# Second attention's opening turns: rows modulated ahead of the rotations, first keys transposed ahead of the second tile's products

## The diff under test

While no scores are made (`s is None`, the first three turns), VectorE joins and normalises the next rows ahead of the bias additions of the current tile's products, GpSimd modulates them ahead of the query rotation instead of between the query and key rotations, and in the third turn TensorE transposes the first tile's keys ahead of the second tile's query and key/value products instead of behind them. All other turns keep their order. No instruction is added or removed.

```diff
 # GpSimd, turn()
                         nc.gpsimd.tensor_tensor(r1[:, 1:2], ..., ALU.pow).then_inc(rstd, 1)
+                    if s is None and y is not None:
+                        modulate(y)
                     if p is not None:
...
                         rotate(p, slice(0, NHEAD), 0, NHEAD).then_inc(roped_q, 1)
...
-                    if y is not None:
-                        pool.wait_ge(xhat, y + 1)
-                        st.did(mul(h, h, mod[:, 1, 1]))
-                        st.settle()
-                        nc.gpsimd.tensor_tensor(h, h, mod[:, 1, 0], ALU.add).then_inc(h_done, 1)
+                    if s is not None and y is not None:
+                        modulate(y)          # the same five lines
 # TensorE, turn()
                         turn_probs(a, 0)
+                    if f is not None and s is None:
+                        turn_keys(f, w)
                     if p is not None:
                         pe.wait_ge(hT_out, p + 1)
...
                         scores(s, 3)
-                    if f is not None:
-                        pe.wait_ge(kx_done, f + 1)
-                        pe.wait_ge(q_in, f + 1)
-                        if w is not None:
-                            pe.wait_ge(x_out, w + 1)
-                        for c in range(NKV1):
-                            mm = nc.tensor.transpose(ba[:, c * P:(c + 1) * P], kx[:, c]..., ident[:])
-                        mm.then_inc(kT_mm, 1)
+                    if f is not None and s is not None:
+                        turn_keys(f, w)      # the same seven lines
 # VectorE, turn()
+                    if s is None and y is not None:
+                        join_rows(y)
+                        statistics(y)
                     if f == 0:
                         meta_values()
...
                         nc.vector.tensor_copy(kx[:], ...).then_inc(kx_done, 1)
-                    if y is not None:
+                    if s is not None and y is not None:
                         join_rows(y)
                         statistics(y)
+                    if s is None and y is not None:
+                        normalise(y)
                     if p is not None:
                         dve.wait_ge(q_mm, p + 1)
...
-                    if y is not None:
-                        dve.wait_ge(rstd, y + 1)
-                        dve.wait_ge(stats, y + 1)
-                        if y:
-                            dve.wait_ge(hT_mm, y)
-                        nc.vector.tensor_scalar(h, x_res[:, y], ..., ALU.subtract, ALU.mult).then_inc(xhat, 1)
+                    if s is not None and y is not None:
+                        normalise(y)         # the same five lines
```

More of the change, by code:

```diff
@@ L1549, in rotate, with modulate @@
                     return nc.gpsimd.tensor_tensor(x, x, rot[:, rows], ALU.add)
+                def modulate(y):
+                    pool.wait_ge(xhat, y + 1)
+                    st.did(mul(h, h, mod[:, 1, 1]))
+                    st.settle()
+                    nc.gpsimd.tensor_tensor(h, h, mod[:, 1, 0], ALU.add).then_inc(h_done, 1)
                 st.did(nc.gpsimd.memset(kT[:], 0.0))
@@ L1674, in turn_probs, with turn_keys @@
                         mm.then_inc(pT_mm, 1)
+                def turn_keys(f, w):
+                    pe.wait_ge(kx_done, f + 1)
+                    pe.wait_ge(q_in, f + 1)
+                    if w is not None:
+                        pe.wait_ge(x_out, w + 1)
+                    for c in range(NKV1):
+                        mm = nc.tensor.transpose(ba[:, c * P:(c + 1) * P], kx[:, c].rearrange("p r d -> p (r d)"), ident[:])
+                    mm.then_inc(kT_mm, 1)
                 def turn(y, p, f, s, a, w, z):
@@ L1745, in turn @@
                         scores(s, 3)
-                    if f is not None:
-                        pe.wait_ge(kx_done, f + 1)
-                        pe.wait_ge(q_in, f + 1)
-                        if w is not None:
-                            pe.wait_ge(x_out, w + 1)
-                        for c in range(NKV1):
-                            mm = nc.tensor.transpose(ba[:, c * P:(c + 1) * P], kx[:, c].rearrange("p r d -> p (r d)"), ident[:])
-                        mm.then_inc(kT_mm, 1)
+                    if f is not None and s is not None:
+                        turn_keys(f, w)
                     if a is not None:
@@ L1832, in statistics, with normalise @@
                     nc.vector.tensor_scalar(st1[:, 7:8], st1[:, 7:8], EPS, None, ALU.add).then_inc(stats, 1)
+                def normalise(y):
+                    dve.wait_ge(rstd, y + 1)
+                    dve.wait_ge(stats, y + 1)
+                    if y:
+                        dve.wait_ge(hT_mm, y)
+                    nc.vector.tensor_scalar(h, x_res[:, y], st1[:, 6:7], r1[:, 1:2], ALU.subtract, ALU.mult).then_inc(xhat, 1)
                 def z_statistics(i):
@@ L1894, in turn @@
                         maxima(s, 1)
-                    if y is not None:
-                        dve.wait_ge(rstd, y + 1)
-                        dve.wait_ge(stats, y + 1)
-                        if y:
-                            dve.wait_ge(hT_mm, y)
-                        nc.vector.tensor_scalar(h, x_res[:, y], st1[:, 6:7], r1[:, 1:2], ALU.subtract, ALU.mult).then_inc(xhat, 1)
+                    if s is not None and y is not None:
+                        normalise(y)
                     for i in z:
```

## The computation

```python
h = _layernorm(x) * (1 + ca) + sa
q = (h @ Wq + bq)                     # 16 heads of 32
k, v = split(h @ Wkv + bkv)           # 4 key/value heads of 32
q, k = apply_rope(q, pos), apply_rope(k, pos)
# chunks of 128 queries; keys: the first 16 rows and a causal window of 128
attn = softmax(where(allowed, q @ k.T / sqrt(32), -inf))
x = x + ga * ((attn @ v) @ Wo + bo)
```

## The kernel as it stood

| | |
|---|---|
| median of 3 runs | 2155.86 us (2152.45 to 2158.63) |
| profiled execution, own time | 2150.72 us |
| profiled execution, span | 2148.9 us |
| mean granted TensorE clock | 0.969 |
| busy: PE / DVE / ACT / POOL | 93% / 47% / 35% / 34% of the span |
| opening turns of the second attention | about 1189 to 1233 us of the span |
| PE busy, 1172.00 to 1200.50 us | 1.68 us |
| PE busy, 1226.50 to 1233.20 us | 2.65 us |

### Profiler output for the unedited kernel

How to read it: one execution, slowest core, us unless ns; L and a number is a source line. 1 busy time by engine, 2 the same in 40 slices (tenths; PEclk the granted TensorE clock), 3 DMA queues, 4 the chain that set the end, 5 groups by cost and what they waited for, 6 DMA issues and landing times. The chain is left out here.

```text
span 2148.9 us, 38660 instructions
## 1 busy us (share of the span) xinstructions
PE 1997.5 (93%) x11187; PEld 1312.9 (61%) x11189; DVE 1003.2 (47%) x3238; ACT 742.4 (35%) x1747; POOL 733.3 (34%) x668
## 2 busy tenths in 40 slices
PE   7898867999999999999998489999889999999998
PEld 4666544555555555555554256666558878788786
DVE  3577667333566222222222366676544443443432
ACT  1233226222222222222222167777743322232222
POOL 1344300455555555555554454544401011011000
PEclk9999889999999999999999689999999999999999
DMA  9113441798878788888887210100011221121220
GB/s 331 46 65 105 156 145 59 182 232 199 195 175 214 178 200 217 204 224 195 213 221 160 78 40 26 34 4 4 31 50 59 69 75 63 59 78 59 78 69 20
DMA packets 107160, 258.55 MB, mean 120 GB/s; under 512 B 25520, under 2 KB 29232, under 8 KB 106928
## 3 DMA queue, kind: packets, MB, share of 16 engines
q1 hardware_dynamic: 64496, 160.69, 23.0%
q0 software_dynamic: 35552, 88.63, 20.3%
q10 hardware_dynamic: 7008, 7.87, 1.1%
HBM read 196.55 MB, written 59.54 MB: 119 GB/s over the span
## 5 line engine op out<-in xcount | busy, mean ns | idle before, releaser
L1269 PE MATMUL bank<-arena 128*128 x1272 | 440.0, 489 | 1.7 <-ACT arena L1310 0.9
L1222 POOL DMA_INDIRECT x_sum<-route,arena x158 | 254.5, 1611 | 183.6 <-DVE route L1386 146.6
L1269 PEld LDWEIGHTS bank<-arena 128*128 128x128 f32 x1272 | 229.8, 191 | 132.9 <-issue 7.0
L1286 PE MATMUL bank<-arena 96*128 x632 | 298.7, 595 | 3.1 <-issue 2.7
L1233 POOL DMA_INDIRECT arena<-h_moe,arena x158 | 156.1, 988 | 221.6 <-DVE arena L1380 214.7
L1373 DVE SCALAR_TENSOR_TENSOR arena<-arena,bank 128x192 f32<-128x192 f32 x159 | 66.0, 415 | 304.8 <-ACT arena L1305 304.8
L2038 PE MATMUL bank<-x_hi,w_hi 128*128 128x512 f32 x512 | 201.4, 393 | 6.0 <-DVE x_lo L2167 6.0
L2038 PE MATMUL bank<-x_lo,w_hi 128*128 128x512 f32 x512 | 203.2, 397 | 0.0
L2038 PE MATMUL bank<-x_hi,w_lo 128*128 128x512 f32 x512 | 202.1, 395 | 0.0
L1305 ACT ACTIVATE arena<-bank 128x192 f32<-128x192 f32 x159 | 52.8, 332 | 359.2 <-PE bank L1269 359.2
L1286 PEld LDWEIGHTS bank<-arena 96*128 96x128 f32 x632 | 107.3, 190 | 82.1 <-issue 81.8
(11 more groups left out here) (345 smaller groups left out, 3492.9 us busy)
## 6 DMA issues: line engine op xcount, KB each, us to landing
arena<-in_moe_up SPq DMA_DIRECT2D x64, 768.0 KB, 6.1
ffn_arena<-in_ffn_up SPq DMA_DIRECT2D x61, 512.0 KB, 3.3
arena<-in_moe_down SPq DMA_DIRECT2D x64, 384.0 KB, 7.5
arena<-in_L_wmod SPq DMA_DIRECT2D x12, 1024.0 KB, 6.6
x_sum<-route SPq DMA_DIRECT2D x18, 256.0 KB, 3.1
x_res<-in_L_attn_x SPq DMA_DIRECT2D x1, 4096.0 KB, 25.8
h_moe<-arena SPq DMA_DIRECT2D x16, 256.0 KB, 2.1
x_sum<-x_res SPq DMA_DIRECT2D x16, 256.0 KB, 2.5
```

The source lines that it names most:

```text
L1222: nc.gpsimd.indirect_dma_start(out=x_sum[b], out_offset=bass.IndirectOffsetOnAxis(ap=st_dst[:, b], axis=0), in_=y[:, b], in_offset=None, c ...
L1269: mm = nc.tensor.matmul(psum[2 + b][:, 0:2 * FI], xgT[:, b, k], up_ring[:, bass.ds((e % RING) * UPW + k * 2 * FI, 2 * FI)], start=(k == 0) ...
L1286: mm = nc.tensor.matmul(psum[6 + b][:], hiddenT[:, b, n], down_ring[:, bass.ds((e % RING) * DOWNW + n * C, C)], start=(n == 0), stop=(n == 1))
```

## A guess before measuring

TensorE was taken to bound the second attention, but a chain through GpSimd its opening. About 3 us and 1 us from two turns, together 4, plus 2 us from the clock gave 2150 us, range 2144.5 to 2154.5.

## Timing with the edit

About level: a run takes 0.33% less time than it did.

The changed kernel takes 2148.35 us (median of 19 runs, 2141.45 to 2154.88) against 2155.25 us of the kernel before in the same measurement (19 runs, 2147.94 to 2165.34). The ratio is 0.9967 with a 95% interval of 0.9955 to 0.998: 7.1 us less, with 4.3 to 9.7 us possible. The profiled execution took 2147.79 us, with a span of 2146.0 us.

The account below looks back on a forecast made before the run.

Parts of the forecast that it names:

- The third tile's turn: Second attention's opening: with modulation made earlier, four transposes fit under the query rotation, only query transposes stay behind; about 3 us.
- The second tile's turn: Second attention's opening: query product waits for key copy and four key transposes, starting near 1217.1 instead of 1218.07; 1 us won.
- Nothing later takes it back: Rest of the second attention: the 4 us won in the opening stay, as TensorE has no slack behind it.
- The clock: Two query products in the opening: a shorter idle stretch before them raises the granted clock; 2 us for both, an estimate.
- The size of the whole: Whole kernel: 2150 us; chances 0.42 faster by over 0.3%, 0.54 within 0.3%, 0.04 slower.
- The way to the other side: Opening: waiting for the key copy idles TensorE into low clock, costing 2 us more than the 4 won; 2158 us; slower 0.04.

## Review

### Why the prediction held, and which of its terms did not

**Main cause, shown.** The opening of the second attention is a serial chain: query product, rotation of the queries on GpSimd, modulation of the next tile on GpSimd, transposes, next query product. Modulating ahead of the rotation takes the modulation out of it. From the first to the third tile's key/value product the change saved 6.77 us in the profiles, 4.74 us of it earlier starts and 2.03 us shorter products at a higher granted clock. With products that nobody reads put into TensorE's waits, so that the second and third query products ran at full clock in both kernels, the change still saved 4.64 us there, and the whole times were 6.5 us apart (2142.08 and 2148.61 us) at a mean granted clock of 0.97 in both. With the early modulation alone, the key transposes left at their old place, the kernel took 2144.94 us, a ratio of 0.9945 (0.9926 to 0.9964) to the kernel before. So the waits are the larger part of the gain.

**The third tile's turn, forecast at about 3 us, as the tile's own transposes would fit under the rotation: held.** From the end of the query rotation to the next query product it took 3.95 us before (1229.28 to 1233.23) and takes 0.54 us after (1230.94 to 1231.48), 3.41 us less. The tile's own transposes ran at 1229.32, beneath the rotation, as forecast.

**The second tile's turn, forecast at 1 us: held, and it is what the key move left over.** The query product was forecast to wait now for the key copy and the key transposes, which the change moves ahead of it. It starts 8.61 us behind the first key/value product, 9.77 us before: 1.16 us won. With all of it at full clock, in the pair with filled waits, 0.85 us was won. With the key transposes left behind the products, and the rest of the change kept, it starts at 6.22 us, so moving them gave 2.39 us away there. At the third tile's key/value product 0.72 us of this was left, as the query product itself ran at a lower clock without the key move (6.56 us against 5.31 us). The ratio without it was 0.9945 (0.9926 to 0.9964), against 0.9967 (0.9955 to 0.998) for the whole change; the intervals overlap. The key move by itself gave 0.9997 (0.9985 to 1.0009), no gain.

**Nothing later takes it back: held.** From the third tile's key/value product to the end it is 909.8 us before and 910.1 us after.

**The clock, forecast at 2 us for two products: the number came out, but in part by luck, and a third product was left out.** The second and third query products shrank by 0.54 and 1.49 us, 2.03 us together. The third's gain goes with the wait that fell away: it took 3.60 and 3.70 us, at a clock of 1.00, in the two profiles with the early modulation (the whole change, and the keys left behind), and 5.09 and 4.46 us in the two without (the kernel before, and the key move alone). The second's does not: it took 5.85 us before, 4.88 us with the key move alone, 5.31 us with the whole change and 6.56 us with the keys left behind, so its 0.54 us is luck of this pair as far as the runs show. The first query product, which the sum did not count, went from 5.18 to 6.50 us and gave 1.32 us back in this pair of profiles. TensorE's work ahead of it is the same, and with only the key move it took 5.84 us, with the keys left behind 6.47 us: in these four profiles, all without fillings, the clock rose at different places inside this product. That the change has no part in this is not shown, as the two profiles with the early modulation have the two longest. The Trainium skill's page "TensorE: Matmul & The Clock Gate", in "What's actually happening", calls the number of slow products at a kernel's start variable from run to run; here, behind a long wait within a kernel, the lengths vary as well. So over the three products the clock gave 0.7 us in this pair, not 2, and the forecast clock term is mis-sized for it.

**The size of the whole.** Forecast were 5.9 us less (2150 us); measured 7.1 us less (4.3 to 9.7). That is 0.33% (0.20 to 0.45%), so the runs do not decide between the larger chance, 0.54 on a change within 0.3%, and the 0.42 on more. The profiles give 5.45 us for the opening and 0.3 us lost later. The 2 us between that and the median lie within the interval, and which of them are real stays open: the stretch ahead of the change moved by 2.20 us between the two profiles without having been touched (first transposes at 1200.54 and 1202.74 us), and a low-clock stretch late in the attention stands in the profile before and not in the one with the key transposes alone moved, whose time to the end differs by 1.6 us (909.8 and 908.2 us).

**The way to the other side**, that TensorE, idle for the key copy, falls to the low clock again and loses more than it won, did not come. The second query product ran at a mean clock of 0.68 behind that wait of 1.42 us, against 0.63 before, where TensorE had waited 5.20 us for the modulation. With the keys left behind, and so without the wait for their copy, it ran at 0.56.

### What to carry to other kernels

In a pipeline's opening turns no steady work hides the serial chain between engines, and an order that is free later can cost there; follow the chain of one tile from product to product and take out what belongs to another tile. When such an order is changed, look at each move by itself: here one of two moves made the gain, and the other made one long product start 2.4 us later by putting a wait in front of it, of which 0.7 us was left two products on. Where TensorE waits between short pieces of work, compare the lengths of equal products before calling a difference a gain: one and the same product differed by more than a microsecond between profiles. Products that nobody reads can pay for themselves if they end before the wait does: 8, 5 and 3 of them made the kernel before 0.41% faster, 17, 9 and 5 left it as it was (ratio 0.9997).

### What the runs showed of the hardware

The same query product took 3.60 us at full clock (1.00) and 6.50 us where the mean granted clock was 0.56. In the kernels without fillings, where TensorE was idle for about 26.7 us ahead of the first transposes, the first product began at the lower of the clock's two levels each time (0.50 in its first microsecond). Before the change TensorE waited 3.19 us ahead of the third tile's transposes and the third product had a mean clock of 0.72; after it the longest wait there was 1.04 us and the clock was 1.00. The wait just ahead does not order the clock by itself: in the pair with fewer fillings the first query product, whose row transposes had waited 0.99 us with the change and 2.13 us without, ran at 0.68 with it and at 1.00 without. Filling the waits of the kernel before, which leaves the chain on GpSimd as it is, was worth 0.41% (0.27 to 0.55%) of the whole time.

VectorE and GpSimd slowed each other at one place where they overlapped, in the second tile's turn after the change. The join of two row tiles took 1.06 us beside the end of the query rotation, 0.68 us in the median of its 16, and that step of the rotation took 1.59 us and not 1.27 us as a turn later. The Trainium skill's page "GPSIMD Engine Reference", in "Specifications", says that GpSimd shares its SBUF interfaces with VectorE, and that VectorE's instructions with two SBUF inputs are among those that contend. The join has two, and these numbers agree.
